# Moving vector work to ScalarE and GpSimd, and scores in three fp32r passes, in a fused decoder layer

## What was changed

Cross attention's query and keys are split into high and low fp32r parts, and each block of scores becomes three fp32r products. VectorE makes the query's low part, GpSimd the keys' parts. Three items leave VectorE: the second normalisation (batches 2 to 7) goes to GpSimd, and the gating and the last residual go to GpSimd behind a ScalarE copy out of PSUM. The orders on all four engines change. The scale of the scores goes into the keys.

```diff
-    qx = at("qx", [P, 2, HID], 4 * KB)
+    qx_hi = at("qx_hi", [P, 2, HID], 4 * KB, F32R)
+    qx_lo = at("qx_lo", [P, 2, HID], 128 * KB, F32R)
+    kbd_lo = at("kbd_lo", [P, 2, XH, XK], 132 * KB, F32R)
+    kvl = at("kvl", [P, B, XK], 136 * KB)
+    kvh = at("kvh", [P, B, XK], 137 * KB, F32R)
...
-    kbd = at("kbd", [P, 2, XH, XK], WOH)
+    kbd_hi = at("kbd_hi", [P, 2, XH, XK], WOH, F32R)
...
+    zs = at("zs", [P, HID], WOH + 16 * KB)
+    fs = at("fs", [P, HID], WOH + 18 * KB)
...
         def query(b):
-            pe.wait_ge(h2_ok, b + 1)
+            if b < 2:
+                pe.wait_ge(h2_ok, b + 1)
+            else:
+                pe.wait_ge(h2_later, b - 1)
+            if b:
+                pe.wait_ge(qx_lo_ok, b)
...
-            pe.matmul(b_scores[t % 2][:, :], qx[:, b % 2, i * P:(i + 1) * P],
-                      kbd[:, b % 2, :, :].rearrange("p h k -> p (h k)"), start=True, stop=True).then_inc(xs_ps, 1)
+            cols = slice(i * P, (i + 1) * P)
+            k_hi, k_lo = (t[:, b % 2, :, :].rearrange("p h k -> p (h k)") for t in (kbd_hi, kbd_lo))
+            pe.matmul(b_scores[t % 2][:, :], qx_hi[:, b % 2, cols], k_hi, start=True, stop=False)
+            pe.matmul(b_scores[t % 2][:, :], qx_hi[:, b % 2, cols], k_lo, start=False, stop=False)
+            if i == 0:
+                pe.wait_ge(qx_lo_ok, b + 1)
+            pe.matmul(b_scores[t % 2][:, :], qx_lo[:, b % 2, cols], k_hi, start=False, stop=True).then_inc(xs_ps, 1)
...
         def vtranspose(b):
             pe.wait_ge(vbd_ok, b + 1)
             pe.wait_ge(qx_ok, min(b + 2, B))
+            pe.wait_ge(qx_lo_ok, min(b + 2, B))
             pe.transpose(b_query[:, 0:P], vbd[:, :, :].rearrange("p h k -> p (h k)"), ident).then_inc(vbT_ps, 1)
...
         def down(b):
             if b:
-                pe.wait_ge(fin_ok, b)
+                pe.wait_ge(fs_ok, b)
...
             if s + 1 < B:
                 query(s + 1)
-            if leaves:
-                turn(fb)
             if attends:
                 xscores(s, 1)
             if mixes:
                 xtranspose(NT * s - 1)
+            if leaves:
+                turn(fb)
             if attends:
                 vtranspose(s)
             if leaves:
...
-            act.activation(qx[:, b % 2, :], b_query[:, :], ACT.Identity, bias=bq).then_inc(qx_ok, 1)
+            act.activation(qx_hi[:, b % 2, :], b_query[:, :], ACT.Identity, bias=bq).then_inc(qx_ok, 1)
...
+        def copy_z(b):
+            act.wait_ge(z_ps, b + 1)
+            if b:
+                act.wait_ge(zg_ok, b)
+            act.activation(zs[:, :], b_z[:, :], ACT.Copy).then_inc(zs_ok, 1)
+        def copy_f(b):
+            act.wait_ge(f_ps, b + 1)
+            if b:
+                act.wait_ge(fin_ok, b)
+            act.activation(fs[:, :], b_z[:, :], ACT.Copy).then_inc(fs_ok, 1)
+        act.wait_ge(kvx_ok, 2)
+        act.wait_ge(l_ps, N)
+        act.activation(kvh[:, :, :], kvx[:, 0, :, :], ACT.Copy).then_inc(kvh_ok, 1)
         copy_query(0)
         for s in range(B + 3):
             fa, fb = s - 2, s - 3
             attends, mixes, routes, leaves = s < B, 1 <= s <= B, 0 <= fa < B, 0 <= fb
             if s + 1 < B:
                 copy_query(s + 1)
-            if leaves:
-                copy_zT(fb)
             if routes:
                 rsqrt3(fa)
             if mixes:
...
                 xexp(NT * s)
             if mixes:
                 copy_xt(s - 1, 3)
+            if leaves:
+                copy_zT(fb)
             if attends:
                 copy_vT(s)
                 xexp(NT * s + 1)
+            if leaves:
+                copy_f(fb)
             if routes:
                 copy_h3T(fa)
             if attends:
...
             if attends:
                 xexp(NT * s + 3)
+            if routes:
+                copy_z(fa)
...
-            if b >= 2:
-                dve.wait_ge(qx_ps, b - 1)
             dve.tensor_scalar(h2[:, b % 2, :], xs[:, b, :], mv2[:, b, 0:1], rs2[:, b:b + 1], ALU.subtract,
                               ALU.mult).then_inc(h2_ok, 1)
         def context_bias():
             dve.wait_ge(small_in, 16)
-            dve.tensor_scalar(hms[:, :], hmask, float(XD) ** -0.5, None, ALU.mult).then_inc(hms_ok, 1)
             dve.wait_ge(bias_ps, 1)
-            dve.tensor_scalar(kvb[:, 0, :], PO[:, 0:XK], bk, None, ALU.mult).then_inc(kvb_ok, 1)
+            dve.tensor_scalar(kvb[:, 0, :], PO[:, 0:XK], bk, float(XD) ** -0.5, ALU.mult, ALU.mult).then_inc(kvb_ok, 1)
             dve.tensor_scalar(kvb[:, 1, :], PO[:, XK:2 * XK], bv, None, ALU.mult).then_inc(kvb_ok, 1)
         def context_keys():
             dve.wait_ge(kvb_ok, 2)
             dve.wait_ge(kvx_ps, 1)
             for a in range(2):
-                dve.tensor_tensor(kvx[:, a, :, :], Wp[:, a * B * XK:(a + 1) * B * XK].rearrange("p (b k) -> p b k", b=B),
-                                  kvb[:, a, :].unsqueeze(1).broadcast_to([P, B, XK]), ALU.add).then_inc(kvx_ok, 1)
+                dve.scalar_tensor_tensor(out=kvx[:, a, :, :], in0=Wp[:, a * B * XK:(a + 1) * B * XK].rearrange("p (b k) -> p b k", b=B),
+                                         scalar=(float(XD) ** -0.5, 1.0)[a], in1=kvb[:, a, :].unsqueeze(1).broadcast_to([P, B, XK]),
+                                         op0=ALU.mult, op1=ALU.add).then_inc(kvx_ok, 1)
         dve.memset(krT[:, :, 0:WIN], 0.0).then_inc(pads_ok, 1)
         dve.memset(pw[:, :], 0.0).then_inc(pads_ok, 1)
...
+        def query_lo(b):
+            dve.wait_ge(qx_ok, b + 1)
+            if b >= 2:
+                dve.wait_ge(xs_ps, NT * (b - 1))
+            dve.scalar_tensor_tensor(out=qx_lo[:, b % 2, :], in0=b_query[:, :], scalar=bq, in1=qx_hi[:, b % 2, :].bitcast(F32),
+                                     op0=ALU.add, op1=ALU.subtract).then_inc(qx_lo_ok, 1)
...
         def choose_gate(b):
             dve.wait_ge(marks, 5 * b + 5)
             dve.wait_ge(es_ok, b + 1)
+            if b:
+                dve.wait_ge(zg_ok, b)
...
-        def gated(b):
-            dve.wait_ge(z_ps, b + 1)
-            dve.wait_ge(gate_steps, 4 * b + 4)
-            if b:
-                dve.wait_ge(zT_ps, b)
-            dve.tensor_tensor(zg[:, :].rearrange("p (e r) -> p e r", r=RANK),
-                              b_z[:, :].rearrange("p (e r) -> p e r", r=RANK),
-                              spread(gt[:, :], RANK), ALU.mult).then_inc(zg_ok, 1)
...
-        def finish(b):
-            dve.wait_ge(f_ps, b + 1)
-            if b >= 2:
-                dve.wait_ge(stored[b % 2], 16 * (b // 2))
-            dve.tensor_tensor(fin[:, b % 2, :], b_z[:, :], xs[:, b, :], ALU.add).then_inc(fin_ok, 1)
+        dve.wait_ge(l_ps, N)
+        query_lo(0)
         for s in range(B + 3):
             fa, fb = s - 2, s - 3
             attends, mixes, routes, leaves = s < B, 1 <= s <= B, 0 <= fa < B, 0 <= fb
-            if leaves:
-                lo_zT(fb)
             if attends:
                 xmax(NT * s)
             if routes:
                 normalise3(fa)
+            if s + 1 < B:
+                query_lo(s + 1)
             if attends:
                 xmax(NT * s + 1)
+            if leaves:
+                lo_zT(fb)
+            if attends:
                 xsum(NT * s)
             if s == 0:
                 newton(1)
...
                 xmax(NT * s + 2)
             if attends:
                 xsum(NT * s + 1)
-            if leaves:
-                finish(fb)
             if attends and leaves:
                 xmax(NT * s + 2)
             if attends and not leaves:
...
                 choose_gate(fa)
             if attends:
                 xsum(NT * s + 3)
-            if s + 2 < B:
-                normalise2(s + 2)
-            if routes:
-                gated(fa)
             if mixes:
                 second_residual(s - 1)
                 stats3(s - 1)
...
-            pool.tensor_tensor(kbd[:, b % 2, :, :], kvx[:, 0, b, :].unsqueeze(1).broadcast_to([P, XH, XK]),
-                               spread(hms[:, :], XK), ALU.mult).then_inc(kbd_ok, 1)
+            pool.tensor_tensor(kbd_hi[:, b % 2, :, :], kvh[:, b, :].bitcast(F32).unsqueeze(1).broadcast_to([P, XH, XK]),
+                               spread(hmask, XK), ALU.mult)
+            pool.tensor_tensor(kbd_lo[:, b % 2, :, :], kvl[:, b, :].unsqueeze(1).broadcast_to([P, XH, XK]),
+                               spread(hmask, XK), ALU.mult).then_inc(kbd_ok, 1)
...
-        pool.wait_ge(hms_ok, 1)
         pool.wait_ge(kvx_ok, 2)
+        pool.wait_ge(kvh_ok, 1)
+        pool.wait_ge(l_ps, N)
+        pool.tensor_tensor(kvl[:, :, :], kvx[:, 0, :, :], kvh[:, :, :].bitcast(F32), ALU.subtract).then_inc(kvl_ok, 1)
+        pool.wait_ge(kvl_ok, 1)
+        def normalise2(b):
+            pool.wait_ge(rs2_ok, b // HALF + 1)
+            pool.wait_ge(qx_ps, b - 1)
+            pool.tensor_scalar(h2[:, b % 2, :], xs[:, b, :], mv2[:, b, 0:1], rs2[:, b:b + 1], ALU.subtract,
```

(70 more changed lines are left out.)

## The program it belongs to

```python
x = x + attn(layernorm(x), ctx=None)      # 32 heads, 8 groups, linear scan and sliding window, then @ Wo
x = x + xattn(layernorm(x), ctx_4096)     # below, on [8, 128, 512], 128 channels, 512 columns
x = x + ffn(layernorm(x))
# xattn
q = Wq @ query + bq;  k = (Wk @ ctx + bk) @ proj_k;  v = (Wv @ ctx + bv) @ proj_v    # 16 heads of 8, 32 keys
prob = softmax(q.T @ k / sqrt(8));  out = Wm @ (prob @ v) + bm
# ffn
scores = (x @ Wr.T) @ keys.T                       # 64 experts
gate = softmax over the 16 highest, 0 elsewhere
z = (x @ A.T).reshape(.., 64, 8) * gate[..., None]
out = z.reshape(.., 512) @ B.T * 2
```

## The kernel as it stood

| what | value |
|---|---|
| profiled execution / its span | 902.41 us / 900.2 us |
| busy over the span: PE, DVE, ACT, POOL | 843.4, 670.5, 500.2, 543.0 us |
| 790 to 850 us, of 60 us: PE, DVE, ACT, POOL busy | 55.2, 52.9, 27.2, 23.4 us |
| granted clock 710 to 750 / 770 to 850 us | 0.91 / 1.00 |
| PE busy 710 to 730, 730 to 750 us, of 20 each | 16.6, 12.1 us |
| an fp32 scores product in the chain (two records) | 0.86 us |
| an fp32r 128x512 product, start to start in the up-projection | 0.23 us |
| one up- or down-projection on PE (12 products) | 2.8 us |
| VectorE, maximum and subtraction / sum and reciprocal of a block | 1.33 / 0.86 us |
| ScalarE copy of a 128x512 bank | 0.59 us |

### Profiler output for the unedited kernel

The page is one execution under the profiler, slowest core; times in us unless marked ns, Lnnn a source line. Parts: engine busy times, 40 slices in busy tenths (PEclk is TensorE's granted clock), DMA queues, the critical chain, the costliest instruction groups (busy, mean ns, idle before and its releaser), DMA issues.

```text
span 900.2 us, 15351 instructions
## 1 busy us (share of the span) xinstructions
PE 843.4 (94%) x4956; PEld 690.0 (77%) x4956; DVE 670.5 (74%) x1328; ACT 500.2 (56%) x1324; POOL 543.0 (60%) x544
## 2 busy tenths in 40 slices
PE   4799999999999999999999999999999967889986
PEld 3688888888888888888888888888888743555554
DVE  7646877678777868686878677767788769888963
ACT  2645566666565656575656656665656425444431
POOL 0456776767675767585867667676776617343320
PEclk9899999999999999999999999999999999999999
DMA  8501011001100110101010111100000000000000
GB/s 252 146 24 47 14 48 47 25 24 36 37 24 24 36 40 21 48 25 36 12 48 24 36 30 43 36 24 25 24 28 21 0 1 1 1 25 12 13 24 23
DMA packets 26782, 31.67 MB, mean 35 GB/s; under 512 B 2624, under 2 KB 15168, under 8 KB 26704
## 3 DMA queue, kind: packets, MB, share of 16 engines
q1 hardware_dynamic: 26704, 30.70, 11.3%
HBM read 28.59 MB, written 2.10 MB: 34 GB/s over the span
## 4 chain that ended last, share of the span: by engine, by line
PE 81%; DVE 9%; issue 4%; POOL 3%; ACT 2%; DMA 0%; SPq 0%; POOLq 0%; DVEq 0%; ACTq 0%
PE bank L546 6%; PE bank L544 6%; PE bank L545 6%; PE bank L611 6%; PE bank L612 6%; PE bank L601 6%; PE bank L586 6%; PE bank L574 6%; PE bank L505 4%; PE bank L507 3%; PE bank L506 3%; PE bank L555 3%; PE bank L563 3%; PE bank L595 3%; PE bank L533 2%
## 5 line engine op out<-in xcount | busy, mean ns | idle before, releaser
L1582 POOL TENSOR_TENSOR qr<-qs,cst 128x512 f32<-128x512 f32 x64 | 83.1, 1298 | 152.8 <-ACT qs L945 152.8
L544 PE MATMUL bank<-wq_hi,hT_hi 128*128 128x512 f32 x256 | 110.5, 431 | 0.0
L953 ACT ACTIVATE eq<-qs,qmx 128x128 f32<-128x128 f32 x256 | 99.7, 399 | 14.0 <-DVE qmx L1259 14.0
L945 ACT ACTIVATE qs<-bank 128x512 f32<-128x512 f32 x64 | 38.2, 598 | 123.1 <-PE bank L546 123.1
L611 PE MATMUL bank<-wo_hi,oF 128*128 128x512 f32 x256 | 104.6, 409 | 1.3 <-ACT oF L978 1.3
L546 PE MATMUL bank<-wq_hi,hT_lo 128*128 128x512 f32 x256 | 101.8, 398 | 0.0
L1259 DVE TENSOR_REDUCE qmx<-qs 128x4 f32<-128x512 f32 x64 | 43.8, 685 | 77.8 <-ACT qs L945 77.7
L612 PE MATMUL bank<-wo_lo,oF 128*128 128x512 f32 x256 | 101.5, 397 | 0.0
L545 PE MATMUL bank<-wq_lo,hT_hi 128*128 128x512 f32 x256 | 100.9, 394 | 0.0
L505 PE MATMUL bank<-wkv_hi,hT_hi 128*128 128x256 f32 x256 | 87.4, 341 | 7.3 <-DVE wkv_lo L1217 2.8
L1575 POOL TENSOR_TENSOR qswap<-qs,cst 128x256 f32<-128x256 f32 x128 | 91.7, 739 | 0.0
(11 more groups left out here) (187 smaller groups left out, 2361.0 us busy)
## 6 DMA issues: line engine op xcount, KB each, us to landing
raw<-in_Wq SPq DMA_DIRECT2D x32, 256.0 KB, 2.8
raw<-in_Wo SPq DMA_DIRECT2D x32, 256.0 KB, 2.6
xs<-in_x SPq DMA_DIRECT2D x8, 256.0 KB, 4.5
raw<-in_Wk SPq DMA_DIRECT2D x16, 128.0 KB, 2.3
raw<-in_Wv SPq DMA_DIRECT2D x16, 128.0 KB, 2.8
ctx_sb<-in_ctxT SPq DMA_DIRECT2D x4, 512.0 KB, 7.0
out_x<-fin SPq DMA_DIRECT2D x8, 256.0 KB, 2.0
raw<-in_AT SPq DMA_DIRECT2D x4, 256.0 KB, 2.6
```

Source lines behind the costliest of these rows:

```text
L544: pe.matmul(Qp[:, :], hi[c], wq_hi[k % 2][:, c, :], start=(c == 0), stop=False)
L953: op = act.activation(eq[:, g, :], qs[:, g, :], ACT.Exp, bias=qmx[:, g:g + 1], accum_out=qsm[:, g:g + 1])
```

## Expected

VectorE, with TensorE nearly as full, was taken to bound the last fifth's steps. Steps +3.2 us, first steps about 1 back, drain +3.2: together +5.4, plus 1 to 2 for the clock, from 903.9 to 910.5 us, range 903 to 920.

## On the chip

The edit cost 3.5% of the run time.

The changed kernel takes 935.0 us (934.29 to 936.32, four runs) against 903.86 (the median of four runs): ratio 1.0351, 95% interval 1.0324 to 1.0379. It is slower by 31 us, outside the forecast range.

A forecast was written before the change was run, and what follows sets the result against it.

The forecast's parts named there:

- Slower, by the late low part: Steady steps of the last fifth: TensorE waits before the up-projection, VectorE then idles 2.3 us and 0.7; slower, chance 0.70.
- The step's length with the clock held: Steady steps: 15.15 us of VectorE work plus 3.0 idle make 18.2 us, 0.65 more in each of five, +3.2 us.
- exposed gatings: Drain: ScalarE copy of 0.6 us plus GpSimd pass of about 1.07 replace 0.67, exposed twice, 2 x 1.0 us.
- I allow 1 to 2 us: Steady steps: longer TensorE waits may bring the granted clock below 1.00, for which 1 to 2 us were allowed.
- give about 1 us back: First steps of the last fifth: they were to return about 1 us of the steady steps' loss.
- The drain, +3.2 us: End of the kernel: gating twice, 1.0 us more each, and last residual, 1.2 more, through ScalarE and GpSimd.
- VectorE's relief: Each step: VectorE loses 0.67, 0.65 and 0.46 us of items, gains about 0.7; the new order takes that back.
- The way to a faster kernel: Late low part doesn't hold TensorE, 0.9 us less VectorE work shortens eight steps, about 899 us; over 0.5% faster, chance 0.15.
- TensorE's gain from three fp32r passes: Cross attention's scores on TensorE: from 0.86 to about 0.70 us each, taken back by the new order.

## Review

### Why the prediction was right in its direction and wrong in its size

The main cause of the 31 us is the new order of the turned product. Its transposes now stand directly ahead of the up-projection on TensorE, its high part later on ScalarE, and its low part on VectorE behind two maxima, a normalisation and the query's low part; TensorE waits ahead of every up-projection, and in most of them its clock falls from 2.4 to 1.2 GHz. The old kernel with nothing but this order altered took 928.5 us against 902.6. The changed kernel with eleven products a step put into TensorE's waits, their results unused (idle products), and its order kept, took 918.2 us against 935.0: about half of the loss is the clock. With VectorE's places alone put earlier, ahead of the normalisation and the second maximum, the changed kernel took 921.0 us; what TensorE's and ScalarE's places cost each was not separated.

- **Slower, by the late low part: right.** The forecast said that VectorE would fall idle afterwards, behind the up-projection, and that TensorE would sit in front of it. An up-projection began 2.15 us after its transposes before (796.62 to 798.77), and begins 3.9 to 5.0 us after them now in the first five steps (846.89 to 851.91 in one, with waits of 2.58 and 1.53 us between). The forecast followed the low part through VectorE's list and left out what TensorE did meanwhile. Before, TensorE had this to do behind the transposes:

```profile
796.62 0.60 PE L797 MATMUL bank<-cst,zg 128*128 128x128 f32 x4
...
797.05 1.02 PE L725 MATMUL bank<-kbd,qx 128*128 128x512 f32 x2
...
797.91 0.60 PE L737 MATMUL bank<-cst,ex 128*128 128x128 f32 x4
...
798.35 0.27 PE L744 MATMUL bank<-cst,vbd 128*128 128x128 f32 x1
```

The second scores and the probabilities' transposes covered the way over ScalarE and VectorE. Now they stand ahead of the transposes, and even where VectorE made the low part directly behind ScalarE's high part TensorE still waited 1.31 us for it, after 0.96 for the query's low part.
- **The step's length with the clock held: near, but low.** Forecast were 18.2 us in place of 17.54. VectorE's work in that sum is 0.14 us too much: 16.1 less 0.67, 0.65 and 0.46 and plus 0.7 is 15.0, not 15.15, and the step would be 18.0. With idle products that keep the clock at 1.00 three steady steps take 18.43, 18.46 and 19.33 us. In the third, two small VectorE items ahead of the query's low part ran while GpSimd made the keys' parts and took 0.59 and 0.78 us, in place of 0.33 and 0.16. First to eighth up-projection takes 119.3 us against 112.6, so 6.7 more (up to 1.8 of them held up by the idle products themselves) where the terms for steps and for the exposed gatings came to about 5.
- **"I allow 1 to 2 us" for the clock: this step failed.** Idle products alone brought the changed kernel from 935.0 to 918.2 us, 15 to 17 us. This is the term that put the time outside the range. The eight up-projections take 34.9 us from first to last product start, 22.4 before and 20.7 with the clock held. The forecast had the sign and the trigger (longer TensorE waits) from the old trace, and there also the size: its output products ran 0.43 us apart at 726 to 729 us after a wait of 2.3 us, and one of its own up-projections did so after waits of 1.01 and 1.17 us, 3.97 us from first to last start instead of 2.6:

```profile
866.61 0.79 PE L780 MATMUL bank<-wq_hi,zgT_hi 128*128 128x512 f32 x1 [1.17 <-DVE zgT_lo L1518]
...
870.58 0.40 PE L782 MATMUL bank<-wq_hi,zgT_lo 128*128 128x512 f32 x1
```

Wholly at the low clock an up-projection takes 4.9 us. That price, multiplied by the steps with the new wait, was never put into the sum. It also returns through VectorE, which has nothing to do until the slow up-projection lets the third scores pass. Such a clock in all eight would alone have given 8 x 2.2 = 18 us.
- The Trainium skill ("TensorE: Matmul & The Clock Gate", Part 1) says that the low clock is the default and that activity lifts it. The idle products bear that out: the stretches from 780 to 840 us have a granted clock of 1.00 with them, 0.83 to 1.00 without. The same page, under HAM oscillation, describes the pattern met here, a wait in each turn of a loop that makes each turn start slow. Here it isn't each turn: after waits of 1.73 and 1.53 us one up-projection kept 2.4 GHz, and after 2.58 and 1.53 us the next one ran wholly at 1.2. The longer wait came with the two small VectorE items slowed beside GpSimd, 0.60 and 0.78 us in place of 0.33 and 0.16.
- **The first steps "give about 1 us back": wrong.** From the first scores to the first up-projection the changed kernel takes 49.6 us against 44.2. Four of these 5.4 us lie behind the fifth query, in the wait ahead of the first up-projection, where the late order first acts. The split scores carry much of it: with the clock held, fp32 scores bring 49.6 down to 45.9. In addition the first scores come 2.9 us later, a term that the forecast did not have: GpSimd makes the keys' parts only after ScalarE has made the high part, at 738.6 us, and TensorE waits 4.98 us there in place of 2.12.
- **The drain, +3.2 us:** its terms were right with the clock held. From the start of the last up-projection's last product to the end is 4.87 us against 3.61, so 1.26 where the last residual was given 1.2. From the last down-projection's last product to the transposes, behind the gating, is 2.23 us against 1.18, so 1.05 where a gating was given 1.0. At the low clock of the changed kernel the end is 3.5 us longer. The distances of the last two up-projections grew by only 0.5 and 0.7 us with the clock held, since the old kernel's last down-projection ran partly at the low clock (products 0.43 us apart up to 889.7 us).
- **VectorE's relief was worth little, as forecast.** With the three items back on it the changed kernel took 936.1 us against 935.0, within the noise. With fp32 scores and the new order, the kernel took 921.8 us with the items moved and 928.5 with them on VectorE, some 5 us apart against their own runs of the kernel before, with intervals that just touch. Most of the time freed became VectorE's idle time: from 780 to 860 us it waits 17.8 us for TensorE's third scores, and with the items back 11.3 for these and the up-projection.
- **The way to a faster kernel**, at "about 899 us" (903.9 - 7 + 3 is nearer 900), asked that the late low part should not hold TensorE. Behind the transposes TensorE waited for it in each of the first five steps, some 1.5 us or more.
- **TensorE's gain from three fp32r passes** (0.70 in place of 0.86 us a product) is in the trace and shortened nothing. With the clock held by idle products, steady steps took 18.4, 18.5 and 19.3 us with split scores and 18.5, 18.6 and 18.3 with fp32 ones.

With the clock held 15 us remain over the kernel before (918.2 against 902.6). The traces put 2.3 before the first scores, 5.4 up to the first up-projection, 6.7 in the steps and 1.1 in the end. The first item is the keys' parts, 2.9 us, less 0.6 of spread. Of the 5.4, 3.7 go with fp32 scores; of the 6.7, up to 1.8 are the idle products' own. Which part of the rest is the order and which the moved items wasn't separated.

### What to carry to other kernels

When an item's place in an engine's list changes, look for what waits for it on another engine: freeing VectorE by a microsecond a step brought a few us at most, while one product's transposes, high part and low part, each placed later in its engine's list, cost 26 us. Look too at what the waiting engine had to do in the meantime, and whether the new order takes that away. If such a wait falls on TensorE, price the work behind it at both clock levels, and multiply by the number of turns. Idle products in the wait are a quick probe of how much of a loss is the clock.

### What the runs showed of the hardware that was not expected

- More work on TensorE made the kernel faster: 88 idle products, 15 to 17 us less.
- The second normalisation (128x512 fp32, a subtraction and a multiplication by a value per partition) took VectorE 0.46 us in four of six batches, 0.66 and 1.10 in the other two, and takes GpSimd 2.1, while GpSimd does two-input products of that size in 1.05 to 1.3 us. One line's instructions in the changed kernel, minimum, median and maximum ns:

```profile
L1727 POOL TENSOR_SCALAR h<-xs,mv,rs x6: 2069/2139/2202, 742.4 to 828.2; 128x512 f32<-128x512 f32 x6
```

A one-input item was thus over four times as long on GpSimd as in VectorE's steady steps, a two-input one not quite twice (gating 1.08 against 0.67 us, last residual 1.27 against 0.65).
- Some VectorE items took longer while GpSimd ran. The 1.10 us above ran beside two two-input passes of GpSimd, and in the changed kernel two items of one column took 0.60 and 0.78 us beside the making of the keys' parts, 0.33 and 0.16 in the step before. That ran beside GpSimd's normalisation, so not every GpSimd item slows them alike.
